# The loads of x and the stores of the result, from SyncE's plain transfers to GpSimd's indirect transfers

## The edit

SyncE no longer moves x and the result. GpSimd issues four indirect transfers of 128 rows for each batch, for the load as for the store. The row numbers are kept on the chip and GpSimd raises them by two batches before each issue but the first two. The load of the next batch stands at step 7 of a slot, behind the other parts of the step, and the store of `f` at step 8, likewise. The load of batch 0 stands ahead of the first slot. The semaphores count four transfers where they counted one.

```diff
+I32 = mybir.dt.int32
...
         cur = sb("cur", [P, 2, NM])
         gate_rows = sb("gate_rows", [P, 2, NG, P])
         x_in = sb("x_in", [P, 2, T])
+        in_rows = sb("in_rows", [P, 2, NC], I32)
+        out_rows_at = sb("out_rows_at", [P, 2, NC], I32)
+        pair_step = sb("pair_step", [P, NC], I32)
         stats = sb("stats", [P, 2, NC, 6])
         moments = sb("moments", [P, 2, NC, 2])
         var_eps = sb("var_eps", [P, 2, NC])
...
         gate_rows_copied = sem("gate_rows_copied")
         gate_rows_stored = sem("gate_rows_stored")
         rows_loaded = [sem(f"gate_rows_loaded{i}") for i in range(2)]
-        x_rows = x.rearrange("b (c p) d -> b p c d", p=P)
-        out_rows = out.rearrange("b (c p) d -> b p c d", p=P)
+        in_rows_ready = sem("in_rows_ready")
+        out_rows_ready = sem("out_rows_ready")
+        x_rows = x.rearrange("b t d -> (b t) d")
+        out_rows = out.rearrange("b t d -> (b t) d")
 
         def chunks(ap):
             return ap.rearrange("p (c d) -> p c d", d=P)
...
+        def first_two(a):
+            return isinstance(a.n, int) and a.n < 2
+
...
 
 
                 sp.dma_start(c_sb[:], c).then_inc(s_c, 16)
-                sp.dma_start(chunks(x_in[:, 0, :]), x_rows[0]).then_inc(x_loaded[0], 16)
                 sp.dma_start(wmod_sb[:], wmod).then_inc(s_wmod, 16)
                 sp.dma_start(decay_all[:], decay.partition_broadcast(P)).then_inc(s_decay, 16)
                 for h in range(H):
...
                 for dst, src in ((ww_sb, w_write), (wr_sb, w_read), (rw_sb, router_w), (b2_sb, b2)):
                     sp.dma_start(dst[:], src).then_inc(s_small, 16)
                 sp.dma_start(b1_sb[:], b1.rearrange("e (a f) -> (e a) f", a=HALVES)).then_inc(s_small, 16)
-                sp.dma_start(chunks(x_in[:, 1, :]), x_rows[1]).then_inc(x_loaded[1], 16)
                 for q in range(4):
                     es = slice(4 * q, 4 * q + 4)
                     sp.dma_start(w1_raw[:, es, :],
...
                     sp.dma_start(gate_rows[:, a.par, :, :],
                                  gates_dram[:, a.n, :].partition_broadcast(P)).then_inc(rows_loaded[a.par], 16)
 
-                def load_x(a):
+                def next_gate_rows(a):
                     hold(x1_ready, a.n - 1)
                     load_gate_rows(a)
-                    sp.dma_start(chunks(x_in[:, a.par, :]), x_rows[a.n]).then_inc(x_loaded[a.par], 16)
-
-                def store(f):
-                    hold(out_ready, f.n + 1)
-                    sp.dma_start(out_rows[f.n], chunks(out_sb[:, f.par, :])).then_inc(out_stored[f.par], 16)
 
                 def spread_combine(a):
 
...
                                          combine_loaded[a.par][j], 16)
 
                 def slot(b, late, early, f, prepare={}, busy={}):
-                    if f is not None:
-                        store(f)
                     if late is not None and early is not None and not last_one(early):
-                        load_x(early.next())
+                        next_gate_rows(early.next())
                     if late is not None:
                         spread_combine(late)
 
...
 
                 run_slots(sp, slot)
                 for i in range(2):
-                    sp.wait_ge(out_stored[i], 16 * (B // 2))
+                    sp.wait_ge(out_stored[i], 16 * NC * (B // 2))
 
             @block.tensor
             def _(pe):
...
                         first_statistics(a)
 
                 def first_statistics(a):
-                    dve.wait_ge(x_loaded[a.par], 16 * (a.half + 1))
+                    dve.wait_ge(x_loaded[a.par], 16 * NC * (a.half + 1))
                     statistics(a, 0, x_in[:, a.par, :])
 
                 def aggregate_x(a):
...
 
                 def finish(f):
                     dve.wait_ge(ffn_turned, f.n + 1)
-                    wait(dve, out_stored[f.par], 16 * f.half)
+                    wait(dve, out_stored[f.par], 16 * NC * f.half)
                     tt(out_sb[:, f.par, :], x1[:, f.par, :], bank1[:], ALU.add).then_inc(out_ready, 1)
 
                 def modulation():
...
                         nc.gpsimd.tensor_tensor(y_sum[:], y_sum[:], y_w[:, e % 2, :], ALU.add).then_inc(y_added, 1)
 
 
+                def gather_x(a):
+
+                    if not first_two(a):
+                        pool.wait_ge(x_loaded[a.par], 16 * NC * a.half)
+                        nc.gpsimd.tensor_tensor(in_rows[:, a.par, :], in_rows[:, a.par, :], pair_step[:],
+                                                ALU.add).then_inc(in_rows_ready, 1)
+                    pool.wait_ge(in_rows_ready, a.n + 1)
+                    wait(pool, x1_ready, a.n - 1)
+                    stand_alone(pool, pool_passed)
+                    for i in range(NC):
+                        nc.gpsimd.indirect_dma_start(
+                            x_in[:, a.par, i * P:(i + 1) * P], None, x_rows,
+                            bass.IndirectOffsetOnAxis(in_rows[:, a.par, i:i + 1].bitcast(U32),
+                                                      0)).then_inc(x_loaded[a.par], 16)
+
+                def gather_next_x(a):
+                    if not last_one(a):
+                        gather_x(a.next())
+
+                def scatter_out(f):
+
+                    if not first_two(f):
+                        pool.wait_ge(out_stored[f.par], 16 * NC * f.half)
+                        nc.gpsimd.tensor_tensor(out_rows_at[:, f.par, :], out_rows_at[:, f.par, :], pair_step[:],
+                                                ALU.add).then_inc(out_rows_ready, 1)
+                    pool.wait_ge(out_rows_ready, f.n + 1)
+                    pool.wait_ge(out_ready, f.n + 1)
+                    stand_alone(pool, pool_passed)
+                    for i in range(NC):
+                        nc.gpsimd.indirect_dma_start(
+                            out_rows, bass.IndirectOffsetOnAxis(out_rows_at[:, f.par, i:i + 1].bitcast(U32), 0),
+                            out_sb[:, f.par, i * P:(i + 1) * P], None).then_inc(out_stored[f.par], 16)
+
+
                 late_parts = {(6, 0): (normalize_x1,), (9, 1): (split_h2,), (11, 0): (exp_gap,)}
-                early_parts = {(1, 1): (normalize_x,), (11, 1): (scale_h,), (12, 0): (modulate_tokens,),
+                early_parts = {(1, 1): (normalize_x,), (7, 2): (gather_next_x,), (11, 1): (scale_h,), (12, 0): (modulate_tokens,),
                                (14, 0): (gate_read,), (14, 1): (base_x,)}
-                ffn_parts = {(0, 1): (add_last,)}
+                ffn_parts = {(0, 1): (add_last,), (8, 2): (scatter_out,)}
 
 
                 add_at = {4: 1, 6: 2, 8: 3, 10: 4, 12: 5, 14: 6}
 
                 def slot(b, late, early, f, prepare={}, busy={}):
+                    if early is not None and first(early):
+                        gather_x(early)
                     for k in range(EH):
                         def parts(side):
                             do_parts(k, side, (f, ffn_parts), (late, late_parts), (early, early_parts))
...
                                allow_small_or_imprecise_dtypes=True)
                 nc.gpsimd.iota(expert_ids[:], pattern=[[0, NC], [1, E]], base=0, channel_multiplier=0,
                                allow_small_or_imprecise_dtypes=True).then_inc(s_pool, 1)
-                pool.wait_ge(s_pool, 4)
+                nc.gpsimd.iota(in_rows[:], pattern=[[T, 2], [P, NC]], base=0, channel_multiplier=1).then_inc(in_rows_ready, 2)
+                nc.gpsimd.iota(out_rows_at[:], pattern=[[T, 2], [P, NC]], base=0,
+                               channel_multiplier=1).then_inc(out_rows_ready, 2)
+                nc.gpsimd.iota(pair_step[:], pattern=[[0, NC]], base=2 * T, channel_multiplier=0).then_inc(s_pool, 1)
+                pool.wait_ge(s_pool, 5)
 
                 run_slots(pool, slot)
 
```

## The program it belongs to

```python
mod = (silu(c) @ wmod).reshape(16, 6, 1, -1)
sa, ca, ga, sb, cb, gb = ...          # ga, gb kept away from zero
h = layernorm(x) * (1 + ca) + sa
x = x + ga * (h + retention(h, W_write, decay, alpha) @ W_read.T)
h = layernorm(x) * (1 + cb) + sb
logits = h @ router_w.T               # 8 experts
top2, idx = top_k(logits, 2); p = softmax(top2)
y[e] = gelu(h @ w1[e].T + b1[e]) @ w2[e].T + b2[e]
x = x + gb * sum_e combine[t, e] * y[e]
```

## Where the time went without the edit

| | before |
|---|---|
| device time, median of 2 runs | 678.27 us (677.74 to 678.8) |
| span of the profiled execution | 674.2 us |
| TensorE matmul busy | 567.3 us, 84% |
| VectorE busy | 532.8 us, 79% |
| ScalarE busy | 387.1 us, 57% |
| GpSimd busy | 455.2 us, 68% |
| chain that ended last | PE 38%, DVE 24%, issue 20%, POOL 11%, ACT 4%, DMA 1% |

### One profiled run, no edit

One profiled execution on the slowest core, in us unless ns is written; L12 is line 12 of the kernel. 1 busy time (PEld: TensorE's weight loads), 2 busy tenths in 40 slices (PEclk: granted clock), 3 DMA queues, 4 the chain that ended last, 5 costly groups with the idle time before them and its releaser, 6 DMA issues.

```text
span 674.2 us, 11074 instructions
## 1 busy us (share of the span) xinstructions
PE 567.3 (84%) x2983; PEld 445.9 (66%) x2983; DVE 532.8 (79%) x1209; ACT 387.1 (57%) x633; POOL 455.2 (68%) x480
## 2 busy tenths in 40 slices
PE   6699989797979859798597976979769797989995
PEld 6586767585767638676376754857647676767673
DVE  4367888979888857988588885798947889988886
ACT  5155738484656726566274752847527475665873
POOL 4454967777686936869378684776847778693834
PEclk7789989898999988999798997989989799998998
DMA  4314042330605042050410504316042140505050
GB/s 132 83 29 134 21 125 45 77 94 25 145 2 150 19 127 43 1 151 17 127 43 10 158 0 127 43 25 143 1 126 43 32 137 1 141 1 142 1 141 17
DMA packets 62161, 48.54 MB, mean 72 GB/s; under 512 B 2752, under 2 KB 61984, under 8 KB 62112
## 3 DMA queue, kind: packets, MB, share of 16 engines
q1 hardware_dynamic: 62112, 48.03, 28.0%
HBM read 43.54 MB, written 4.48 MB: 71 GB/s over the span
## 4 chain that ended last, share of the span: by engine, by line
PE 38%; DVE 24%; issue 20%; POOL 11%; ACT 4%; DMA 1%; DVEq 1%; POOLq 0%; ACTq 0%; SPq 0%
DVE g_lo L710 6%; POOL xhat L975 5%; PE ps_y L421 4%; PE ps_mid L412 4%; PE ps_mid L410 4%; PE ps_mid L411 4%; PE ps_y L423 3%; PE ps_y L422 3%; PE bank L432 3%; PE bank L510 3%; DVE state L778 3%; PE bank L496 3%; ACT g_hi L601 2%; PE bank L520 2%; POOL rstd L966 2%
## 5 line engine op out<-in xcount | busy, mean ns | idle before, releaser
L598 ACT ACTIVATE g<-ps_mid,b1t 128x512 f32<-128x512 f32 x256 | 176.5, 690 | 167.9 <-PE ps_mid L412 156.8
L710 DVE TENSOR_TENSOR g_lo<-g,g_hi 128x512 fp32r<-128x512 f32 x256 | 227.3, 888 | 55.1 <-ACT g_hi L601 54.7
L1052 POOL TENSOR_TENSOR y_sum<-y_sum,y_w 128x512 f32<-128x512 f32 x96 | 143.5, 1495 | 100.8 <-DVE y_w L719 99.0
L601 ACT ACTIVATE g_hi<-ps_mid,b1t 128x512 fp32r<-128x512 f32 x256 | 175.2, 684 | 0.0
L421 PE MATMUL ps_y<-g_hi,w_hi 128*128 128x512 f32 x256 | 113.5, 444 | 24.7 <-DVE g_lo L710 24.3
L719 DVE SCALAR_TENSOR_TENSOR y_w<-ps_y,b2t,combine_all 128x512 f32<-128x512 f32 x128 | 95.1, 743 | 36.4 <-issue 31.4
L410 PE MATMUL ps_mid<-h_hi,w_hi 128*128 128x512 f32 x256 | 112.4, 439 | 0.1
L412 PE MATMUL ps_mid<-h_hi,w_lo 128*128 128x512 f32 x256 | 105.4, 412 | 0.0
L411 PE MATMUL ps_mid<-h_lo,w_hi 128*128 128x512 f32 x256 | 105.2, 411 | 0.0
L423 PE MATMUL ps_y<-g_hi,w_lo 128*128 128x512 f32 x256 | 105.0, 410 | 0.0
L422 PE MATMUL ps_y<-g_lo,w_hi 128*128 128x512 f32 x256 | 105.0, 410 | 0.0
(11 more groups left out here) (141 smaller groups left out, 899.5 us busy)
## 6 DMA issues: line engine op xcount, KB each, us to landing
combine_all<-combine_rows SPq DMA_DIRECT2D x64, 512.0 KB, 9.7
x_in<-in_L_attn_out SPq DMA_DIRECT2D x16, 256.0 KB, 7.0
out<-out_sb SPq DMA_DIRECT2D x16, 256.0 KB, 2.4
gate_rows<-gate_rows_dram SPq DMA_DIRECT2D x16, 192.0 KB, 6.9
w_raw<-in_L_ffn_w SPq DMA_DIRECT2D x8, 256.0 KB, 6.1
wmod_sb<-in_L_wmod SPq DMA_DIRECT2D x1, 384.0 KB, 3.7
combine_rows<-combine_t SPq DMA_DIRECT2D x16, 16.0 KB, 1.4
ww_sb<-in_L_attn_W_write SPq DMA_DIRECT2D x1, 64.0 KB
```

The costliest lines, as they stand in the source:

```text
L598: nc.scalar.activation(g[:, k % 4, :], ps_mid[k % 2][:], ACT.Gelu, bias=b1t[:, k:k + 1]).then_inc(g_ready, 1)
L601: nc.scalar.activation(g_hi[:, k % 4, :], ps_mid[k % 2][:], ACT.Gelu, bias=b1t[:, k:k + 1]).then_inc(g_hi_ready, 1)
L710: tt(g_lo[:, k % 4, :], g[:, k % 4, :], g_hi[:, k % 4, :].bitcast(F32), ALU.subtract).then_inc(g_lo_ready, 1)
L1052: nc.gpsimd.tensor_tensor(y_sum[:], y_sum[:], y_w[:, e % 2, :], ALU.add).then_inc(y_added, 1)
```

## On the chip

| | before | after |
|---|---|---|
| device time, median of 2 runs | 678.27 us | 846.58 us (844.33 to 848.82) |
| span of the profiled execution | 674.2 us | 842.5 us |
| GpSimd busy | 455.2 us, 68% | 573.5 us, 68% |
| GpSimd in the chain that ended last | 11% | 34% |

What follows compares the result with a forecast made beforehand. The prediction took a 37.5 us round of engines waiting for each other as the bound, with GpSimd's issues delaying gap_exp. Rounds with both groups 74 us, with one 7, start and end 9: 90 on 678.3, so 768 us, range 715 to 825.

Steps and rivals of the forecast that it cites:

- GpSimd's order ahead of gap_exp: Second half of a round: GpSimd works back to back up to gap_exp, and in-order VectorE passes its wait to all engines.
- removing SyncE's transfers gains nothing: SyncE's 32 plain transfers land in 7.0 and 2.4 us off the path, so taking them away saves no time.
- The forecast's round of 37.5 us: Whole kernel: engines waiting for each other, about 37.5 us for each batch, were said to bound it, not transfers.
- 8 x 1.1 - 2.6 = 6.2 us: Each of 12 rounds with loads and stores: eight issues less GpSimd's spare time; together 74 us.
- An issue of 1.1 us by estimate: GpSimd's time for one indirect issue, priced by no row: estimated at 1.1 us, between 0.7 and 1.5.
- The 2.6 us to spare: GpSimd between gap_exp's end at 396.50 us and VectorE's gap_sum at 399.10: about 2.6 us taken as free in each round.
- The start, the end and the rounds with one group: First load and last store, 4 x 1.1 us each, 9 us; four rounds with only loads or stores, 7 us.
- 1.8 forecast: Each of four rounds with only loads or only stores: 4 x 1.1 - 2.6 = 1.8 us, together 7 us.

## Looking back

### Why the kernel became slower, and where the prediction missed

**The main cause.** GpSimd issues eight indirect transfers in a round, and each group of four, with the addition that raises its row numbers, holds it for 6.5 or 6.2 us, between the normalization and the subtraction h_lo and the power gap_exp, where it was already working back to back. VectorE goes in order and needs the third weighted sum and then gap_exp, and TensorE needs h_lo and later what VectorE makes, so TensorE was busy for only 11.3 of the 18.7 us from the end of the normalization to the end of gap_exp, a stretch that took 7.4 us before. Shown by two runs: with plain transfers and the same time spent on useless powers in the same places the kernel took 832.3 us; with the indirect transfers moved behind gap_exp it took 768.2 us, against 846.6 us. Undone by halves, the loads alone cost 81 us and the stores alone 83.5 us of the 168.

**The direction and the bound were right.** The prediction said that GpSimd's order ahead of gap_exp bounds the round, not its busy share of 68%, and that removing SyncE's transfers gains nothing. VectorE's wait for gap_exp rose from nothing to 95.7 us. The forecast's round of 37.5 us holds for ten of the fifteen intervals between two gap_exp before the change; four take 44.8 to 46.2 us, but they grew by as much as the others.

**The size was not.** 768 us was forecast, with 825 us as the upper bound, and 846.6 us came. The step that failed is the term of a round, "8 x 1.1 - 2.6 = 6.2 us": it measured 11.0 us in twelve rounds, 58 us of the missing 78. Its parts:

- An issue of 1.1 us by estimate takes 0.97 us and a gap of 0.30. In one round the two groups of four run from 434.91 to 439.81 and from 442.18 to 447.25 us, 10.0 us in place of 8.8: 1.2 us more.
- The additions to the row numbers were left out, though the diff has them. They take 0.68 and 0.21 us, and the first issue behind each starts 0.91 and 0.88 us later, 2.7 us in all. Moving them to where GpSimd is idle saved 31 us of the whole, 2.1 us a round. This was the largest thing that could be read from the diff and was not.
- The 2.6 us to spare between the end of gap_exp and VectorE's gap_sum were hardly there. VectorE spent the first half of them on the end of a subtraction and its index search, and the second on its comparisons, which took 1.34 us for a pair (0.29 us after the change) beside GpSimd's next operation. After the change all this was done while VectorE waited, but then gap_sum itself took 2.19 us in place of 0.16. From the end of gap_exp to the end of combine it takes 5.79 us before and 5.44 us after, so only 0.35 us came back: in each of the rounds read, GpSimd's operations that follow gap_exp run beside VectorE's small ones, and these are long. No run takes them away, so that they are the reason is argued from the timelines. That the spare time is not there is shown: with 2 us more on GpSimd in each round of the kernel before, the time rose by 20 us, where true spare time would have given none.
- What did come back, about 1.2 us a round, had not been forecast: GpSimd's own operations there run faster while VectorE waits, two additions in 2.59 us instead of 2.98, the next in 1.27 instead of 1.72, the power in 1.04 instead of 1.40.

For one round, read from the timelines before and after, the parts give 6.2 + 1.2 + 2.7 + 2.6 - 0.35 - 1.2 = 11.2 us, as measured (37.47 to 48.65 us).

**The start, the end and the rounds with one group** were put at 16 us and took 36. The first x is at VectorE 8.2 us later (its statistics start at 12.5 instead of 4.3 us): GpSimd first writes its constants, and its four issues run from 4.1 to 9.1 us. The end, from the last gap_exp on, is 8.2 us longer; 5.4 us of it lie behind the finished result, which was ready 8.3 us before the end instead of 2.8 (VectorE wrote it by 834.2 of 842.5 us, and by 671.4 of 674.2 us before). A round with the loads alone grew by 6.5 us and one with the stores alone by 5.9, against 1.8 forecast, again for want of the 2.6 us and the additions.

**One wait was missed.** The loads do not cost through gap_exp but through the third addition, which stands right behind them. With the loads alone VectorE waited 45.2 us for that sum and 3.1 us for gap_exp. With the stores alone it was the other way, 55.6 us for gap_exp. Both are a delay of the same in-order engine, and the two kernels cost nearly the same, 81 and 83.5 us.

### What to carry to other kernels

Before work is given to an engine, look at where its idle time lies: at a busy share of 68% over the run, GpSimd was busy for 7.20 of the 7.38 us where this work was put. Count the small steps that the new operation needs next to it, here the update of its row numbers, which with its wait cost as much as two issues, and move them to where the engine is idle. A space between an operation's end and its consumer's start is time to spare only if the consumer's engine would not be held up anyway; compare the durations of its operations there with those of the same operations elsewhere.

### What the hardware showed that had not been expected

An indirect transfer of 128 rows of 512 bytes costs GpSimd a median of 0.96 us to load and 0.98 us to store, plus 0.30 us to the next, in 64 transfers each. The Trainium skill, page "DMA: Bandwidth & Descriptors", section "Anatomy of one DMA — SWDGE (gpsimd) path", lists descriptor generation as "small, variable" within about 2 us for a transfer. For GpSimd's own time it is not small in these runs, and the measurement decides: GpSimd does nothing else during an issue, and eight of them take 10.0 us of a round. No view splits an issue into parts.

Small operations of VectorE can last until GpSimd's are done. In one round of the changed kernel, gap_sum on four columns took from 450.80 to 452.99 us, and GpSimd's rk_g and h_tok, which read SBUF, from 450.76 to 452.96; the same operation took a median of 0.158 us before. The Trainium skill, page "SBUF — State Buffer", section "Who interferes with whom", says that VectorE in its two-port modes, and with two inputs in SBUF, shares a port pair with GpSimd, and that the one that comes second waits until the first is done. The trace agrees in that gap_sum, which started 0.04 us behind rk_g, took 2.19 us against 0.16 and ended with GpSimd's work; but it lasted through two operations of GpSimd and not only the first, and as it has one input, the rule asks for a two-port mode, which no view shows.
